# A graph network's last stage: fp32 transpositions with the residual added in PSUM, the affine map on two engines, roots for two groups at once

**Profile.** One profiled execution on the slowest core, in us unless ns is written; L12 is line 12 of the kernel. 1 busy time (PEld: TensorE's weight loads), 2 busy tenths in 40 slices (PEclk: granted clock), 3 DMA queues, 4 the chain that ended last, 5 costly groups with the idle time before them and its releaser, 6 DMA issues.

```text
span 1423.6 us, 25658 instructions
## 1 busy us (share of the span) xinstructions
PE 1364.3 (96%) x8804; PEld 1209.4 (85%) x8804; DVE 1199.2 (84%) x3639; ACT 941.7 (66%) x1981; POOL 289.9 (20%) x475
## 2 busy tenths in 40 slices
PE   8899999999999999999999999999999998868987
PEld 6799998989898989899998989898989998754465
DVE  3757989889889888888989888988888889885777
ACT  4456676665767576676666676757666666746778
POOL 0111212112121212121111212121212112110067
PEclk9999999999999999999999999999999999988999
DMA  3000000101010100001010100000000000054524
GB/s 113 16 8 9 16 31 9 38 1 43 4 31 16 31 16 23 23 9 38 9 38 1 46 1 31 16 31 16 30 17 15 32 1 16 16 196 171 160 88 153
DMA packets 29885, 55.40 MB, mean 39 GB/s; under 512 B 3394, under 2 KB 4676, under 8 KB 29636
## 3 DMA queue, kind: packets, MB, share of 16 engines
q1 hardware_dynamic: 29764, 53.84, 11.0%
HBM read 28.66 MB, written 25.17 MB: 38 GB/s over the span
## 4 chain that ended last, share of the span: by engine, by line
PE 84%; DVE 10%; ACT 3%; issue 1%; POOL 0%; SPq 0%; DMA 0%; DVEq 0%; POOLq 0%; ACTq 0%
PE G L814 30%; PE F L708 12%; PE F L719 7%; PE F L892 4%; PE F L805 3%; PE F L696 2%; PE F L798 2%; PE F L677 2%; PE F L737 2%; PE F L731 2%; PE F L687 2%; PE F L743 2%; PE F L792 2%; PE F L775 2%; PE F L751 1%; PE F L725 1%
## 5 line engine op out<-in xcount | busy, mean ns | idle before, releaser
L971 ACT ACTIVATE G<-G,gbias 128x512 f32<-128x512 f32 (+2 forms) x448 | 240.0, 539 | 118.6 <-PE G L814 118.0
L814 PE MATMUL G<-XW,wih 128*128 128x256 f32 (+2 forms) x1584 | 293.1, 323 | 5.7 <-DVE XW L1283 3.4
L814 PEld LDWEIGHTS G<-XW,wih 128*128 128x128 f32 x1584 | 240.0, 190 | 25.4 <-DVE XW L1283 4.9
L814 PE MATMUL G<-hs,whh 128*128 128x256 f32 (+2 forms) x1152 | 207.0, 315 | 0.3 <-DVE hs L1288 0.2
L588 POOL TENSOR_TENSOR XW<-H,XW 128x256 fp32r<-128x256 f32 (+1 forms) x112 | 103.4, 943 | 470.3 <-ACT XW L979 468.6
L708 PE MATMUL F<-y2T,w 128*128 128x512 f32 x768 | 191.2, 398 | 7.0 <-DVE y2T L1158 7.0
L814 PEld LDWEIGHTS G<-hs,whh 128*128 128x128 f32 x1152 | 171.6, 189 | 8.2 <-DVE hs L1293 0.5
L708 PEld LDWEIGHTS F<-y2T,w 128*128 128x128 f32 x768 | 140.1, 188 | 40.0 <-issue 10.1
L984 ACT ACTIVATE tanhc<-cell 128x512 f32<-128x512 f32 (+2 forms) x176 | 89.9, 511 | 52.2 <-DVE cell L1257 28.5
L719 PE MATMUL F<-w,h2T 128*128 128x128 f32 x1024 | 119.5, 275 | 0.0
L719 PEld LDWEIGHTS F<-w,h2T 128*128 128x128 f32 x1024 | 118.1, 192 | 1.2
(11 more groups left out here) (194 smaller groups left out, 2851.8 us busy)
## 6 DMA issues: line engine op xcount, KB each, us to landing
xin<-in_x SPq DMA_DIRECT2D x32, 256.0 KB, 2.6
x_dram<-x SPq DMA_DIRECT2D x32, 256.0 KB, 2.0
hpre_dram<-E SPq DMA_DIRECT2D x32, 256.0 KB, 2.0
X<-hpre_dram SPq DMA_DIRECT2D x8, 1024.0 KB, 9.3
X<-x_dram SPq DMA_DIRECT2D x8, 1024.0 KB, 5.4
out_rows<-fin SPq DMA_DIRECT2D x32, 256.0 KB, 2.0
AGG<-in_l_wihT SPq DMA_DIRECT2D x1, 1024.0 KB, 7.3
AGG<-in_l_whhT SPq DMA_DIRECT2D x1, 768.0 KB, 7.7
```

Of the source, the lines that this page charges most:

```text
L814: i = mm(o, weights[:, a, g * D:(g + 1) * D], data[d], start=first and (a, d) == PASSES[0], stop=last and (a, d) == PASSES[-1], skip_group ...
L971: act.activation(gact[:, 0:width] if g == GATE_G else G[:, g, 0:width], G[:, g, 0:width], ACT.Tanh, bias=gbias[:, p - 1, g:g + 1], scale=1 ...
```

**Timings so far.**

| | before |
|---|---|
| median of 3 runs | 1426.29 us (1425.1 to 1426.31) |
| the profiled execution, its own time | 1425.38 us |
| its span in the profile | 1423.6 us |
| TensorE matmul busy | 1364.3 us (96%) |
| VectorE busy | 1199.2 us (84%) |
| ScalarE busy | 941.7 us (66%) |
| GpSimd busy | 289.9 us (20%) |
| first affine map of the last stage starts | 1357.69 us |

**Reference program.**

```python
def _batchnorm(x, gamma, beta):
    mu = jnp.mean(x, axis=0)
    var = jnp.var(x, axis=0)
    return (x - mu) * jax.lax.rsqrt(var + EPS) * gamma + beta
...
    h = jax.nn.relu(_batchnorm(x @ W1.T + b1, g1, be1))
    out = h @ W2.T + b2
    out = _batchnorm(out, g2, be2)
    return out.reshape(b, n, -1)
...
x = _layernorm(x + _L3_gnn_ref(x, adj, ...), axis=-1)   # x is 128 x 128 x 128, fp32
```

**Change tried.** The four transposing products become true transpositions (`is_transpose`), and the residual's product now follows them in the same bank. Even groups get their affine map on GpSimd, odd ones on ScalarE. GpSimd makes the roots of two groups with one set of instructions. VectorE finishes groups 4, 10 and 15 of every 16. The stage's loops are unrolled on all engines but SyncE.

```diff
--- before.py
+++ after.py
@@ -12,10 +12,11 @@
 HID1, HID2 = 256, 512
 SKIPS = 4
 RING = 4
-VECTOR_PLACE = 3
+VECTOR_FINISH = (4, 10, 15)
 EARLY_PARTS = 6
 TAIL = 8
-BEHIND = 4
+BEHIND = 5
+SUMMED = 4
 PEEL = 8
 EPS = 1e-5
 ALPHA = 0.2
@@ -234,14 +235,14 @@
         scratch = sb("scratch", [128, 128])
         deg = sb("deg", [128, 4])
         dinv = sb("dinv", [128, 1])
-        eps4 = sb("eps4", [128, BH])
-        mhalf = sb("mhalf", [128, BH])
+        eps4 = sb("eps4", [128, 2, BH])
+        mhalf = sb("mhalf", [128, 2, BH])
 
         AGG, AGG_r = twins("AGG", [128, GROUPS, COLS])
         stats1 = sb("stats1", [128, 2, GROUPS, 6])
         stats2 = sb("stats2", [128, GROUPS, 6])
         bn = sb("bn", [128, 16])
-        mone = sb("mone", [128, BH])
+        mone = sb("mone", [128, 2, BH])
         lnst = sb("lnst", [128, 3, 2, BH, 6])
         lnmv = sb("lnmv", [128, 3, 2, BH, 2])
         lnve = sb("lnve", [128, 3, 2, BH])
@@ -340,7 +341,7 @@
         bias_ready = sem("lstm_bias_ready")
         bn_pool = sem("bn_pool")
         hpre_early, hpre_late = sem("hpre_early_parts_back"), sem("hpre_late_parts_back")
-        affine_ready = sem("affine_ready")
+        affine_act, affine_pool = sem("scalar_affine_ready"), sem("pool_affine_ready")
         relu_ready = sem("relu_ready")
         out_filled = sem("out_filled")
         out_kept = sem("out_kept")
@@ -563,14 +564,14 @@
             pool.wait_ge(setup_pool, MEMSETS)
 
             pool.wait_ge(setup_dve, 7)
-            pool.tensor_tensor(dinv[:], deg[:, 3:4], mhalf[:, 0:1], ALU.pow).then_inc(setup_pool, 1)
+            pool.tensor_tensor(dinv[:], deg[:, 3:4], mhalf[:, 0, 0:1], ALU.pow).then_inc(setup_pool, 1)
 
             def make_rstd(n, h, count):
 
                 pool.wait_ge(aggregated[n], count)
-                pool.tensor_tensor(lnve[:, n, h, :], lnmv[:, n, h, :, 1], eps4[:], ALU.add).then_inc(eps_added[n], 1)
+                pool.tensor_tensor(lnve[:, n, h, :], lnmv[:, n, h, :, 1], eps4[:, 0, :], ALU.add).then_inc(eps_added[n], 1)
                 pool.wait_ge(eps_added[n], count)
-                pool.tensor_tensor(lnr[:, n, h, :], lnve[:, n, h, :], mhalf[:], ALU.pow).then_inc(rstd[n], 1)
+                pool.tensor_tensor(lnr[:, n, h, :], lnve[:, n, h, :], mhalf[:, 0, :], ALU.pow).then_inc(rstd[n], 1)
 
             def steps():
                 for step, h, t in PLAN:
@@ -601,21 +602,35 @@
 
 
             pool.wait_ge(bn_dve, 3)
-            pool.tensor_tensor(bn[:, 4:6], bn[:, 2:4], mhalf[:, 0:2], ALU.pow).then_inc(bn_pool, 1)
+            pool.tensor_tensor(bn[:, 4:6], bn[:, 2:4], mhalf[:, 0, 0:2], ALU.pow).then_inc(bn_pool, 1)
             pool.wait_ge(bn_dve, 10)
-            pool.tensor_tensor(bn[:, 12:13], bn[:, 11:12], mhalf[:, 0:1], ALU.pow).then_inc(bn_pool, 1)
-
-            def fin_rstd(g, r):
-
-                pool.wait_ge(f_mv, g + 1)
-                pool.tensor_tensor(fve[:, r, :], fmv[:, r, :, 1], eps4[:], ALU.add)
-                pool.tensor_tensor(fnm[:, r, :], fmv[:, r, :, 0], mone[:], ALU.mult).then_inc(f_eps, 1)
-                pool.wait_ge(f_eps, g + 1)
-                pool.tensor_tensor(frs[:, r, :], fve[:, r, :], mhalf[:], ALU.pow).then_inc(f_pow, 1)
-                pool.wait_ge(f_pow, g + 1)
-                pool.tensor_tensor(fnb[:, r, :], fnm[:, r, :], frs[:, r, :], ALU.mult).then_inc(f_rstd, 1)
-
-            ring(pool, fin_rstd, TAIL)
+            pool.tensor_tensor(bn[:, 12:13], bn[:, 11:12], mhalf[:, 0, 0:1], ALU.pow).then_inc(bn_pool, 1)
+
+            def affine(g):
+
+                if g >= RING:
+                    pool.wait_ge(rows_filled, g - RING + 1)
+                pool.tensor_scalar(oaff[:, g % RING, :], AGG[:, g, :], bn[:, 13:14], bn[:, 14:15], ALU.mult, ALU.add)\
+                    .then_inc(affine_pool, 1)
+
+            def fin_rstd(p):
+
+                r = 2 * p % TAIL
+                two = slice(r, r + 2)
+                pool.wait_ge(f_mv, 2 * p + 2)
+                pool.tensor_tensor(fve[:, two, :], fmv[:, two, :, 1], eps4[:], ALU.add)
+                pool.tensor_tensor(fnm[:, two, :], fmv[:, two, :, 0], mone[:], ALU.mult).then_inc(f_eps, 1)
+                pool.wait_ge(f_eps, p + 1)
+                pool.tensor_tensor(frs[:, two, :], fve[:, two, :], mhalf[:], ALU.pow).then_inc(f_pow, 1)
+                pool.wait_ge(f_pow, p + 1)
+                pool.tensor_tensor(fnb[:, two, :], fnm[:, two, :], frs[:, two, :], ALU.mult).then_inc(f_rstd, 1)
+
+            pool.wait_ge(bn_dve, 13)
+            for g in range(GROUPS + SUMMED):
+                if g < GROUPS and g % 2 == 0:
+                    affine(g)
+                if g >= SUMMED and g % 2 == 0:
+                    fin_rstd((g - SUMMED) // 2)
 
 
         @block.tensor
@@ -898,17 +913,18 @@
             def rows(g, r):
 
                 wait_fin(pe, g, r, TAIL)
-                mm(tail_bank(r), I_[:], X3[:, g, :], start=True, stop=False, skip_group_check=True)
                 o = per_batch(tail_bank(r))
-                pe.wait_ge(affine_ready, g + 1)
+                pe.wait_ge(affine_act if g % 2 else affine_pool, g // 2 + 1)
                 for b in range(BH):
-                    i = mm(o[:, b, :], oaff[:, r % RING, b * N:(b + 1) * N], I_[:], start=False, stop=(b == BH - 1),
-                           skip_group_check=True)
-                i.then_inc(rows_filled, 1)
+                    mm(o[:, b, :], oaff[:, r % RING, b * N:(b + 1) * N], I_[:], is_transpose=True, start=(b == 0),
+                       stop=False, skip_group_check=True)
+                mm(tail_bank(r), I_[:], X3[:, g, :], start=False, stop=True, skip_group_check=True)\
+                    .then_inc(rows_filled, 1)
 
             pe.wait_ge(out_kept, GROUPS)
             pe.wait_ge(x3_back, 16 * 8)
-            ring(pe, rows, TAIL)
+            for g in range(GROUPS):
+                rows(g, g % TAIL)
 
 
         @block.scalar
@@ -1021,14 +1037,15 @@
             ring(act, relu_group)
 
 
-            def affine(g, r):
-                wait(act, rows_filled, late(g, g - RING + 1))
-                act.activation(oaff[:, r % RING, :], AGG[:, g, :], ACT.Identity, bias=bn[:, 14:15],
-                               scale=bn[:, 13:14]).then_inc(affine_ready, 1)
+            def affine(g):
+                if g >= RING:
+                    act.wait_ge(rows_filled, g - RING + 1)
+                act.activation(oaff[:, g % RING, :], AGG[:, g, :], ACT.Identity, bias=bn[:, 14:15],
+                               scale=bn[:, 13:14]).then_inc(affine_act, 1)
 
             def finish(g, r):
-                act.wait_ge(f_rstd, g + 1)
-                if not isinstance(g, int) or g >= RING:
+                act.wait_ge(f_rstd, g // 2 + 1)
+                if g >= RING:
                     act.wait_ge(stored[r % RING], (g - r % RING) * (16 // RING))
                 o = per_batch(tail_bank(r))
                 for b in range(BH):
@@ -1036,16 +1053,12 @@
                                        scale=frs[:, r, b:b + 1])
                 i.then_inc(fin_ready[r % RING], 4)
 
-            def one(g, r):
-                affine(g, r)
-                if (r - BEHIND) % RING != VECTOR_PLACE and (not isinstance(g, int) or g >= BEHIND):
-                    finish(g - BEHIND, (r - BEHIND) % TAIL)
-
             act.wait_ge(bn_dve, 13)
-            ring(act, one, TAIL)
-            for g in range(GROUPS - BEHIND, GROUPS):
-                if g % RING != VECTOR_PLACE:
-                    finish(g, g % TAIL)
+            for g in range(GROUPS + BEHIND):
+                if g < GROUPS and g % 2:
+                    affine(g)
+                if g >= BEHIND and (g - BEHIND) % 16 not in VECTOR_FINISH:
+                    finish(g - BEHIND, (g - BEHIND) % TAIL)
 
 
         @block.vector
@@ -1365,8 +1378,8 @@
                 i.then_inc(f_mv, 1)
 
             def finish(g, r):
-                dve.wait_ge(f_rstd, g + 1)
-                if not isinstance(g, int) or g >= RING:
+                dve.wait_ge(f_rstd, g // 2 + 1)
+                if g >= RING:
                     dve.wait_ge(stored[r % RING], (g - r % RING) * (16 // RING))
                 o = per_batch(tail_bank(r))
                 for b in range(BH):
@@ -1374,12 +1387,10 @@
                                         ALU.subtract, ALU.mult)
                 i.then_inc(fin_ready[r % RING], 4)
 
-            def one(g, r):
-                statistics(g, r)
-                if (r - 2) % RING == VECTOR_PLACE and (not isinstance(g, int) or g >= 2):
-                    finish(g - 2, (r - 2) % TAIL)
-
-            ring(dve, one, TAIL)
+            for g in range(GROUPS):
+                statistics(g, g % TAIL)
+                if g >= 3 and (g - 3) % 16 in VECTOR_FINISH:
+                    finish(g - 3, (g - 3) % TAIL)
             finish(GROUPS - 1, TAIL - 1)
```

**Predicted.** TensorE was taken to set the last stage's pace at 1.75 us a group, ScalarE no less full. Saving 5 us by pace and nearly 1 by roots, less about 0.5, gave 1420.9 us, 8 in 10 between 1417.8 and 1426.0.

**After the run.** Run time stayed within half a per cent, down by 0.35%.

The changed kernel takes 1420.81 us, the median of 6 runs (1419.14 to 1423.57), against 1426.3 us for 6 runs of the kernel before; the ratio is 0.9965 with a 95% interval of 0.9953 to 0.9977, so 3.3 to 6.7 us are gone. The profiled execution took 1423.57 us at a span of 1421.7 us. It entered the last stage 2.13 us later than that of before (the first refill of `xin`, some 41 us into the run, was already 1.66 us later).

The account below looks back on a forecast made before the run.

Parts of the forecast that it names:

- TensorE sets the pace, and what it gives back is capped by the next engine: Last stage: TensorE's matmuls take 1.75 us a group; ScalarE is no less full at 10.00 of 10 us, VectorE at 9.18.
- Four transpositions take 0.43 us, a group 1.29: TensorE, last stage: one piece per transposition, not two; four take 0.43 us, with the 0.86 us residual 1.29 a group.
- ScalarE falls to about 1.45 us by losing every other map: ScalarE, last stage: loses every other 0.82 us map, takes 26 groups' finishes instead of 24; 1.75 falls to about 1.45 us.
- GpSimd's power of eight columns takes 1.62 us, a round of two groups 3.0: GpSimd, last stage: power 1.62 us, a pair's roots 2.2, with the affine map 3.0 per pair, 1.5 a group.
- The strongest way to the other side: GpSimd's affine map takes 1.6 us rather than 0.7; a pair costs 3.8, the pace is 1.9, the kernel ends near 1430.
- The new pace is 1.53 to 1.6 us, held by VectorE and GpSimd: Last stage: the time per group becomes 1.53 to 1.6 us, with VectorE and GpSimd holding it.
- the 1.53 us that it was reckoned at: VectorE, last stage: finishes 6 groups where it had 8, so its 1.61 us a group falls to about 1.53.
- Roots taken together at the end save nearly 1 us: End of the last stage: GpSimd making roots together saves nearly 1 us more, beyond the pace.
- About 0.5 us lost at the start, 5 saved by the pace: Last stage: residual no longer ahead of the first map costs about 0.5 us; 30 periods times 0.17 save 5 us.

**Why the prediction was right.**

The prediction named 1420.9 us, 8 in 10 between 1417.8 and 1426.0; measured were 1420.81 us against 1426.3 before. That it falls within 0.1 us of the forecast is luck; the path, TensorE relieved down to what the next engines allow, is what came true, while the term for the end of the stage failed. The main cause of the gain is that the last stage was held by TensorE at 1.75 us a group with ScalarE right behind it at 1.71, and that the change relieves both at once: the first to the last statistics fell from 55.49 to 49.35 us. Relieving either alone gains nothing, as the runs show.

- **"TensorE sets the pace, and what it gives back is capped by the next engine": shown.** The kernel before with the transpositions alone took 1424.91 us, ratio 0.9996 with 1 inside its interval; TensorE then waited for ScalarE's maps, and ScalarE was busy 10.00 of 10 us. The changed kernel with the products put back took 1426.75 us, and its stretch of statistics 55.46 us, that of before.
- **"Four transpositions take 0.43 us, a group 1.29": right.** They hold TensorE for 0.44 us, a group for 1.30. The Trainium skill, Perfetto Trace Analysis, section Transposes, asks for the transpose rather than a standard matmul, since it skips the arithmetic; the traces agree that it is the quicker one, 0.44 us where the products took 0.89, and no run here shows the arithmetic itself.
- **"ScalarE falls to about 1.45 us by losing every other map": its necessity is shown.** With every map back on ScalarE the pace was 1.82 us and the kernel took 1428.91, ratio 1.0020, slower than before. The 1.45 itself was not measured; a map has 0.71 us of the changed kernel's chain of waits, and half of that off the 1.82 gives an estimate of 1.46.
- **"GpSimd's power of eight columns takes 1.62 us, a round of two groups 3.0": right.** They took 1.637 and 3.07 us, the map's own record 0.769. The extrapolation of 0.15 us per column from one, two and four columns held. The strongest way to the other side, a map of 1.6 us on GpSimd that would have made the kernel slower, did not come. With the roots made singly two groups cost GpSimd 4.10 us and the kernel took 1432.82, so the pairing is what pays for the maps there.
- **"The new pace is 1.53 to 1.6 us, held by VectorE and GpSimd": the pace was 1.59, but the holders were three, and VectorE was over-reckoned.** With the power replaced by a product (1417.17 us) GpSimd left the chain of waits, and the pace fell to 1.49, with VectorE busy 9.79 and ScalarE 10.00 of 10 us. GpSimd's waits thus cost 0.10 us a group above a floor that VectorE and ScalarE share. VectorE cannot need the 1.53 us that it was reckoned at when the pace is 1.49. In the chain of that run VectorE has 60% and ScalarE 24%; what either would hold alone was not tried.
- **"Roots taken together at the end save nearly 1 us": wrong, and the step that failed.** From the last statistics to the last finish the end grew from 4.94 to 5.30 us. Before, the roots of the last group but one ran beside VectorE's last statistics (from 1416.02 us on), and those of the last group followed at once, as GpSimd's timeline of before shows:

```profile
1416.18 0.20 POOL L611 TENSOR_TENSOR fve<-fmv,eps 128x4 f32<-128x4 f32 x1 [0.31 <-DVE fmv L1364]
...
1417.84 0.20 POOL L611 TENSOR_TENSOR fve<-fmv,eps 128x4 f32<-128x4 f32 x1
```

  A pair has to wait for its second group. In the changed kernel GpSimd stood idle for 1.54 us, and then made both:

```profile
1414.47 0.20 POOL L621 TENSOR_TENSOR fve<-fmv,eps 128x8 f32<-128x8 f32 x1 [1.54 <-DVE fmv L1377]
...
1414.91 1.64 POOL L624 TENSOR_TENSOR frs<-fve,mhalf 128x8 f32<-128x8 f32 x1
```

  So it took from the end of VectorE's last statistics to the end of the last roots 2.43 us where it had been 2.20, because GpSimd, which used to be still at the group ahead for 0.49 us and then took 1.71 us, now starts after 0.08 us but takes 2.35 us for the two. The other 0.13 us are the last finish, now ScalarE's. The last two groups also end together, and the last store was issued 0.70 us after the last finish instead of 0.16. Up to that store the end lost 0.90 us where nearly 1 was to be saved.

- **"About 0.5 us lost at the start, 5 saved by the pace": both were mis-sized, largely by one and the same 0.85 us.** The start lost 1.05 us, since the first residual, which used to run while the constants were made, now stands between the first map and the first statistics. The chains of waits have, before (start us, us, what)

```profile
1358.56 1.87 PE F L905 x8
1360.43 1.71 PE F L901 x2
```

  and in the changed kernel

```profile
1360.81 1.09 PE F L919 x4
1361.89 1.71 PE F L921 x2
```

  A residual of 1.71 us is twice the 0.86 of the groups from 1370 us on. The granted clock was 0.50 from 1360 to 1362 us before and from 1360 to 1364 us after, the lower of the clock's two levels (1.2 against 2.4 GHz), where TensorE had just stood idle for 2.64 and 5.38 us; from 1366 us on it was 1.00 in both. Before, the slow residual was the second group's and fell behind the first statistics; now it is the first group's and falls ahead of them. So 0.85 us moved across that mark, into the loss at the start and out of the time that follows; at the start the transpositions gave 0.78 us back, 1.09 us where the products took 1.87. The move across the mark is most of why the pace saved 6.14 us and not 5: the forecast took 1.75 us a group for before, the steady figure, but over the whole stretch it averaged 1.79, its first period being 2.64 us. Together the start and the pace gave 5.09 us where 4.5 had been summed.

So the sum in the stage came to 1.05 - 6.14 + 0.36 = -4.73 us up to the last finish, and to -4.19 up to the last store, where -5.5 had been summed. The medians differ by 5.49 us, and the interval of 3.3 to 6.7 us holds all of these; the runs spread by more than the miss at the end.

**What to carry to other kernels.**

When several engines are full in one stage, relieving one moves the wait to the next and gains nothing; write down the time per round of each engine, and change them together until the largest falls. The Trainium skill, Perfetto Trace Analysis, section Identifying the Most-Contended Engine, says to start with the engine of highest occupancy, but to judge TensorE's headroom by its FLOPs and by how busy its weight loads are. Weight loads stood at 7.24 of 10 us before and ScalarE at 10.00, which by that rule points to ScalarE; with ScalarE relieved and TensorE's products kept the kernel gained nothing (ratio 1.0008), so here the measurement decides: TensorE's matmuls were at 10.00 of 10 us as well, and only moving both gave time. Working in pairs makes a bound engine cheaper per item, but the last pair waits for its second item: count the saving in the rounds, and a loss at the end (0.38 us less of power for two groups here, and 0.36 us more from the last statistics to the last finish).

**What the runs showed of the hardware.**

- GpSimd's power of eight fp32 columns took 1.637 us, where one, two and four took 0.555, 0.696 and 1.007, so two groups in one instruction cost 0.38 us less than in two; the other small operations stayed at 0.2 us for eight columns as for four.
- GpSimd's affine map of 512 columns with two per-partition scalars took 0.769 us, against 0.611 for a copy of the same size.
- At a granted clock of 1.00 a transposition's record is as long as a product's, 274 to 276 against 275 ns, but four transpositions hold TensorE for 0.44 us and four transposing products, two instructions each, for 0.89: the pace has to be read from the starts of what follows. The Trainium skill, TensorE: Matmul & The Clock Gate, Part 4, gives about 275 ns for a bf16 transpose in a kernel; the fp32 records here have the same length.
- The granted clock stayed at 1.00 from 1370 to 1410 us although matmul busy had fallen from 10.00 to 8.2 to 8.8 of 10 us.
